# Step two's probabilities scaled on VectorE, and the halving sums of step two put ahead of the first multiply of run 0

## The diff under test

Three things. GpSimd no longer multiplies step 1's `gain` by the inverted sums; VectorE does, between `invert_den(1)` and `split_prob(1)`. Step 1's three late halvings stand ahead of `tower_first(4)`, which is run 0's first `inject`. And on TensorE the second pair's `spread_dx(0, 1)` stands behind `finish(1)`, no longer ahead of it.

```diff
-            def weigh_prob(s):
+            def weigh_exp(s):
 
                 pool.wait_ge(S("s_exp"), s + 1)
+                if s > 0:
+                    pool.wait_ge(S("prob"), s)
                 pool.tensor_tensor(gain, prob[s], rstd[s], ALU.mult).then_inc(S("gain"), 1)
+            def weigh_prob(s):
                 pool.wait_ge(S("gain"), s + 1)
                 pool.wait_ge(S("inv_den"), s + 1)
                 pool.tensor_tensor(by_n(prob[s]), by_n(gain), bcast_n(rden, N), ALU.mult).then_inc(S("prob"), 1)
...
             mean(1, 1)
+            weigh_exp(0)
             weigh_prob(0)
             for c in range(EARLY_HALVES[0]):
                 halve_early(0, c)
-            weigh_prob(1)
+            weigh_exp(1)
...
+            def weigh_prob(s):
+                dve.wait_ge(S("gain"), s + 1)
+                dve.wait_ge(S("inv_den"), s + 1)
+                dve.tensor_tensor(by_n(prob[s]), by_n(gain), bcast_n(rden, N), ALU.mult).then_inc(S("prob"), 1)
...
             invert_den(1)
+            weigh_prob(1)
             split_prob(1)
...
             halve_first(1)
-            tower_first(4)
             halve_v(1, 1)
             halve_v(1, 2)
             halve_v(1, 3)
+            tower_first(4)
             finish(1)
...
             tower_first(6)
             finish(1)
+            tower_first(7)
             tower_rest()
...
         if k == 6:
             spread_dx(0, 0)
+        if k == 7:
             spread_dx(0, 1)
```

More of the change, by code:

```diff
@@ L245, in mean @@
                 pool.tensor_tensor(rf, mean_t[:, 0:T], mean_t[:, T:2 * T], ALU.add).then_inc(S("rf_sum"), 1)
+            def weigh_exp(s):
+                pool.wait_ge(S("s_exp"), s + 1)
+                if s > 0:
+                    pool.wait_ge(S("prob"), s)
+                pool.tensor_tensor(gain, prob[s], rstd[s], ALU.mult).then_inc(S("gain"), 1)
             def weigh_prob(s):
-                pool.wait_ge(S("s_exp"), s + 1)
-                pool.tensor_tensor(gain, prob[s], rstd[s], ALU.mult).then_inc(S("gain"), 1)
                 pool.wait_ge(S("gain"), s + 1)
```

## The program it belongs to

```python
h = tok(x)                                       # stage A, on 32 images of 64x64 pixels, 64 channels
h = h + attn(layernorm(h))                       # stage B: two state-space scans, forward and backward, and a conv
h = h + ffn(layernorm(h))                        # stage C: 16 experts, top 2
# stage A, for every 4x4 patch p (256 a image) with its n = 16 pixels and 8 heads:
attn   = softmax(einsum("bhpd,bhpnd->bhpn", q * scale, k))
aggre  = einsum("bhpn,bhpnd->bhpd", attn, v)
h      = reduce_feats + aggre @ proj_w.T + proj_b
# stage B, one scan (per image, 8 heads, 16 x 16 states):
step: h = h * exp(dt * A) + dt * B * x;  y = sum(h * C)
```

## The kernel as it stood

| | us |
|---|---|
| median of 3 runs (lowest, highest) | 282.86 (282.78, 283.88) |
| the profiled execution | 281.41 |
| its span on the slowest core, core 5 | 279.3 |
| spans of the eight cores | 274.2 to 279.3 |

### One profiled run, no edit

How to read it: one execution, slowest core, us unless ns; L and a number is a source line. 1 busy time by engine, 2 the same in 40 slices (tenths; PEclk the granted TensorE clock), 3 DMA queues, 4 the chain that set the end, 5 groups by cost and what they waited for, 6 DMA issues and landing times.

```text
span 279.3 us, 2655 instructions; the slowest of 8 cores (274.2 to 279.3 us)
## 1 busy us (share of the span) xinstructions
PE 206.1 (74%) x804; PEld 69.9 (25%) x804; DVE 208.5 (75%) x229; ACT 147.4 (53%) x223; POOL 164.9 (59%) x103
## 2 busy tenths in 40 slices
PE   1899987986667575678468784777163899999992
PEld 1443441232123220123111420112000143333330
DVE  0537699793878999999999898899999148645441
ACT  1475662258824967848743697657500075433330
POOL 0019252406311479965799439999864538787871
PEclk9999999999658959599959797598655699999997
DMA  7999400000199537991199905995005443375500
GB/s 137 340 310 333 162 2 0 1 2 1 49 209 231 130 107 173 199 252 40 39 211 234 214 1 128 190 241 138 0 5 123 179 143 118 116 206 176 170 0 20
DMA packets 12146, 37.23 MB, mean 133 GB/s; under 512 B 1348, under 2 KB 3684, under 8 KB 11876
## 3 DMA queue, kind: packets, MB, share of 16 engines
q1 hardware_dynamic: 12132, 37.06, 50.6%
HBM read 34.11 MB, written 1.38 MB: 127 GB/s over the span
## 4 chain that ended last, share of the span: by engine, by line
DVE 33%; PE 28%; issue 10%; DMA 6%; ACT 5%; POOL 3%; POOLq 1%; DVEq 0%; ACTq 0%
DVE arena L1316 10%; DVE psum L1308 7%; PE psum L932 6%; PE psum L923 6%; DMA arena<-dt_rows 5%; PE psum L924 5%; PE psum L857 3%; PE psum L880 2%; DVE arena L470 2%; DVE arena L478 2%; DVE arena L509 1%; DVE arena L453 1%; DMA dt_rows<-arena 1%; DVE arena L1349 1%; PE psum L873 1%
## 5 line engine op out<-in xcount | busy, mean ns | idle before, releaser
L1246 POOL TENSOR_TENSOR arena<-arena 128x1024 f32<-128x1024 f32 (+1 forms) x36 | 75.8, 2118 | 33.6 <-DVE arena L1316 31.1
L1316 DVE TENSOR_TENSOR_SCAN arena<-arena,psum 128x1024 f32<-128x1024 f32 (+1 forms) x36 | 73.3, 2044 | 3.4 <-DVE psum L1308 1.4
L1125 ACT ACTIVATE arena<-arena,neg_a 128x510 f32<-128x510 f32 x64 | 41.8, 709 | 20.6 <-DMA arena<-dt_rows 20.2
L1265 POOL TENSOR_TENSOR arena<-arena 128x512 f32<-128x512 f32 x32 | 40.6, 1272 | 14.7 <-ACT arena L1156 14.7
L1308 DVE TENSOR_TENSOR psum<-psum,arena 128x1024 f32<-128x1024 f32 x32 | 38.8, 1213 | 3.4 <-PE psum L857 2.7
L1156 ACT ACTIVATE arena<-psum 128x512 f32<-128x512 f32 x32 | 19.0, 598 | 39.4 <-PE psum L924 39.3
L1425 DVE TENSOR_TENSOR arena<-psum,arena 128x512 f32<-128x512 f32 x32 | 21.9, 689 | 20.4 <-POOL arena L1265 19.3
L880 PE MATMUL psum<-arena,pack 128*32 128x512 f32 x128 | 27.5, 810 | 8.8 <-POOL arena L1246 8.7
L861 PE MATMUL psum<-arena,rsel 96*128 96x512 bf16 x48 | 16.8, 436 | 20.4 <-DVE arena L1316 20.4
L923 PE MATMUL psum<-arena 128*128 128x512 f16 x64 | 25.5, 398 | 4.7 <-DVE arena L1316 4.7
L924 PE MATMUL psum<-arena 128*128 128x512 f16 x64 | 25.3, 395 | 0.0
(11 more groups left out here) (168 smaller groups left out, 315.4 us busy)
## 6 DMA issues: line engine op xcount, KB each, us to landing
arena<-dt_rows SPq DMA_DIRECT2D x32, 512.0 KB, 7.5
arena<-d_rows SPq DMA_DIRECT2D x14, 512.0 KB, 4.5
arena<-in_xin SPq DMA_DIRECT2D x8, 512.0 KB, 11.3
w_raw<-in_wmoe SPq DMA_DIRECT2D x1, 2048.0 KB, 21.6
arena<-arena SPq DMA_DIRECT2D x12, 128.0 KB, 6.6
pack<-in_params SPq DMA_DIRECT2D x1, 1178.0 KB, 16.9
dt_rows<-arena SPq DMA_DIRECT2D x4, 256.0 KB, 2.0
arena<-d_rows SPq DMA_DIRECT2D x4, 256.0 KB, 3.6
```

The source lines that it names most:

```text
L1125: act.activation(by_seq(wide(t.decay, n, 1))[:, :, 1:T], by_seq(wide(t.landing, n, 1))[:, :, 1:T], ACT.Exp, scale=core.neg_a[:, at:at + 1] ...
L1246: pool.tensor_tensor(part, part, t.cm[r % 2].unsqueeze(1).to_broadcast([128, w, WIDE]), ALU.mult).then_inc(S("ch"), w)
L1265: pool.tensor_tensor(part, part, wide(t.landing, n, 1), ALU.mult).then_inc(S("act_d"), 1)
L1316: dve.tensor_tensor_scan(wide(t.state, n, w), wide(t.decay, n, w), wide(t.dx_bank, n, w), 0.0, ALU.mult, ALU.add)\
```

## Forecast, written ahead of the run

VectorE, nine tenths busy from about 90 to 214 us, was taken as the bound. Part one's 0.87 us plus 0.45 for parts two and three brought `scale(1)` 1.3 us earlier: 282.86 - 1.3, rounded 281.5 us, range 280.1 to 283.0.

## On the chip

Faster: a run takes 0.89% less time than it did.

| | before | changed |
|---|---|---|
| median, us | 282.92 | 280.62 |
| profiled execution, us | 281.41 | 280.71 |
| spans of the eight cores in it, us | 274.2 to 279.3 | 272.8 to 278.7 |

The ratio is 0.9911 with a 95% interval of 0.9886 to 0.9936; measured once more it was 0.9928 [0.9897, 0.9958], with a median of 280.64 us. The medians fell by 2.3 us, where 1.3 were forecast; the ratios put the gain at 2.5 and 2.0 us. A median here is of all executions, while ratios and mean spans leave out slow ones, in which the four cores of one die run over 1% longer at a lower clock or the whole stands over 1.5% above the fastest. The two profiled executions differ by 0.7 us only. That of before was 1.5 us under its median, and that of after stood at its own, which is why the time of a single execution of this kernel says little.

The account below looks back on a forecast made before the run.

Parts of the forecast that it names:

- the new wait: VectorE at `scale(1)` (L1312) would wait some 2 us for ScalarE's root (L1074), replacing two waits that go.
- signs of being wrong: L687 to root under 6 or over 8 us on most cores, first decays after 84 us, or VectorE's later idle growing.
- the way: From the start of `finish(1)`'s matmul (L675, later L687) to the end of ScalarE's root; forecast 6.7 to 7.0 us.
- the main case: Spreading and what follows at opposite TensorE clocks: `scale(1)` at about 89.1 us, 1.3 us earlier; 281.5 us, chance 0.52.
- Part one: Step 1's product on VectorE in 1.22 us; `prob_high` starts at the table load's end, gaining 0.87 us.
- Part two: Halvings ahead of the multiply: `finish(1)`'s matmul starts at 82.25 us and not 86.03, 3.78 us earlier.
- if that were all: VectorE ready for `scale(1)` at 87.0 us instead of 90.42, a gain of 3.4 us without waiting for the root.
- Part three: Six spreading matmuls between `finish(1)`'s matmul and the root delay `scale(1)`, leaving it 1.3 us earlier than 90.42 us.
- All four sums of the way: By TensorE clock: slow spreading, fast rest 6.69 us; the reverse 6.95; all fast 5.42; all slow 8.22.
- Rivals 1 and 2: TensorE from L687 to root: all fast, 280.2 us, chance 0.16; all slow, 283.0 to 283.5 us, chance 0.16.
- The first rival's reason: TensorE's pause between its projections and `spread_prob` would be 0.87 us shorter, in favour of a fast clock throughout.
- The rule on the clock: On TensorE, a shorter pause before spreading favours full clock; a new pause of about 0.9 us may delay the rise.

Follow-up runs that it names:

- product_only: Changed kernel with halvings and spreading matmuls put back as before, leaving only step 1's product on VectorE: 281.32 us, ratio to before 0.9957.
- no_split: Changed kernel with `spread_dx(0, 1)` ahead of `finish(1)` again, product and halvings still changed: 278.36 us, ratio to before 0.9860.
- halvings_only: Kernel before with only the halvings moved ahead of the first multiply; product on GpSimd, all twelve spreading matmuls ahead of `finish(1)`: 280.07 us, ratio 0.9914.
- changed_filled: Changed kernel plus four matmuls of constants in TensorE's pause ahead of the first spreading matmul: 280.40 us, ratio to before 0.9915.
- z_early: Changed kernel with the z projection `project_in(0, "z")` moved into TensorE's pause ahead of the first spreading matmul: 280.24 us, ratio to before 0.9933.

## Looking back

### Why the prediction was right or wrong

**The direction, the range and the new wait** were right: 280.62 us lies in 280.1 to 283.0, and L1312 waits for the root. The size was too small, 1.3 us for 2.3. And one of the forecast's own signs of being wrong came true: the way was to be neither under 6 nor over 8 us on most cores, and six of eight lie outside, four at 5.3 and two at 8.1 us (five and one in the second profile). So the time fell into the range although TensorE's clock, which the main case took to come to the same on every core, did not.

**Part one.** The price (1.22 forecast, 1.23 us measured) and the release at the table load's end were right. So was the gain of 0.87 us at L491; it is 0.85 us on some cores and up to 1.2 on others, where the clock is back at 2.4 GHz for the last four matmuls of `spread_prob` (L650: 0.68 and 0.60 us for two each on core 5, 1.91 us for all four on core 1). The step that failed is the one behind it, that "all of it moves by 0.87": product_only shows 0.17 us left at `scale(1)`. The chain moved, and TensorE's clock did not move with it.

**Part two.** From L491 to L687 it was to be 82.25 - (79.42 - 0.87) = 3.70 us and is 3.79. Right. The 3.4 us, "if that were all", are about what no_split reaches, 3.2 us in the mean, and halvings_only, which lacks the product, reaches 2.6.

**Part three.** All four sums of the way were made from two cores' rows, and three of them are on record as lengths of real cores: 5.42 for 5.33, 6.69 to 6.95 for 6.94 to 7.00, and 8.22 for 8.10 to 8.17. The mixed length was partly luck. It had been added up from either all spreading slow and the rest fast, or the reverse. On core 2 the clock is low through the spreading, L687 (1.22 us) and the second six matmuls (2.59), and high for the z projection (1.03) and what follows. What failed is the choice among them, "I take a mixed case because the two cores come out alike". Two of eight cores had the mixed case, four the fast one and two the slow one. In the mean of eight `scale(1)` came 31.34 - 29.43 = 1.91 us earlier, not 1.3. Rivals 1 and 2 were not rivals of the forecast but its neighbours: they took place beside it, on other cores of the same execution. And that the two cores came out alike before was no sign that the clock hardly matters. On four cores the fast spreading was followed by a pause of 2.44 us and then by the slow way, on three the slow spreading by 1.17 us and the fast way; core 0 had 12.2 us instead of 11.0. The first rival's reason does not hold for the spreading of `dx`: the pause ahead of it did not shrink (2.19 us on core 1 before and after). The one ahead of `spread_prob` did, from 2.56 to 1.71 us.

**The rest of the kernel.** "A gain at `scale(1)` should reach the end whole" is not borne out, but how much is given back stays open. From `scale(1)` to the end it is 181.97 us before and, in the two profiles of the changed kernel, 182.97 and 182.26. Single cores of before differ by more, 181.3 to 184.9 us, and the profiled execution of before was a short one, with a mean span of 276.8 us against 277.3 over the 21. The mean spans are firmer. They gain 1.1 us where `scale(1)` gained 1.9 and 2.3 (changed), 1.5 where it gained 2.6 (halvings_only), but 3.0 of 3.2 (no_split) and 0.16 of 0.17 (product_only). The last sign of being wrong, VectorE's idle time from 90 to 214 us, grew from 6.4 to 8.0 us in the mean of the cores, in both profiles; but with everything 2 us earlier this window also takes in 2 us more of what comes behind. One place where time is lost on core 1 of the changed kernel is run 1's end, where VectorE again waits for TensorE at 1.2 GHz:

```profile
143.13 1.23 DVE L1322 TENSOR_TENSOR psum<-psum,arena 128x1024 f32<-128x1024 f32 x1 [0.70 <-PE psum L874]
...
147.54 1.23 DVE L1322 TENSOR_TENSOR psum<-psum,arena 128x1024 f32<-128x1024 f32 x1 [0.74 <-PE psum L870]
```

On core 5 the two wait 0.16 us at most. That the clock alone makes the later stretch longer on some cores was not tested.

**The sum.** Forecast: 1.3 at `scale(1)`, nothing given back. Measured: 1.91 less 1.00, 0.9 us, between the first two profiles (their executions differ by 0.7 us, 281.41 and 280.71, where the forecast had 280.1), and 277.32 - 276.21 = 1.1 us in the mean span of all. The forecast of 1.3 is near that by two errors that cancel: too little at `scale(1)`, and nothing lost behind it. The time of the launch fell by more, because it follows the slowest core: its span fell from 280.35 to 278.58 us in the mean. Why the slowest core gained 1.8 us and the average core 1.1 stays open. The spread of the eight spans doesn't explain it; their standard deviation went from 1.8 to 2.0 us.

**The rule on the clock.** The Trainium skill, page "TensorE: Matmul & The Clock Gate", section "What's actually happening", has an idle array fall to half its clock and a sustained busy stretch bring it back. The runs agree. On the fall: with the pause of 1.9 to 2.4 us the way takes 5.4 to 5.7 us on seven of eight cores (product_only), with the same pause filled 4.04 on all eight. On the rise: on core 1 of product_only the clock is 0.50 at 80 to 82 us and 1.00 from 84 us, after the twelve spreading matmuls. The pause of 2.18 us in changed_filled and z_early left the clock up at L687 on eleven cores of sixteen, so a pause of this length did not bring the fall every time. The rule was named as cutting both ways and given 0.16 on each side; it should have been followed up by asking, for each pause that the edit makes longer or shorter, which matmuls stand right behind it.

### What to carry to other kernels

When an edit moves waits on an engine that TensorE waits for, list TensorE's pauses before and after and price what stands behind each at both clock levels; here an order that let the waited-for matmul follow straight on earlier work (no_split) was worth 2.3 us more than one that started it 0.64 us sooner. Where the cores of one execution differ in clock, sum the path per core and ask for the share of cores in each case, since the launch takes the slowest. Test the parts of a change apart: here the halvings alone brought as much as the whole change, the product alone gained 0.4%, and the third part, the split, cost 2.3 us.

### What the runs showed of the hardware that I had not expected

A pause of 1.9 to 2.4 us between two stretches of matmuls was followed by half the clock on seven cores of eight (product_only), and four matmuls of 1.03 us in all, put into it, prevented that on all eight. A pause of 2.18 us behind a shorter stretch (six matmuls, 1.47 us) was followed by half the clock on three cores of eight in changed_filled and on two in z_early, and left it up on the others. One kernel in one execution had spans from 272.8 to 278.7 us on its eight cores with the same work on each, and the mean granted clock told them apart: 0.881 on the three shortest, 0.847 on two of the three longest.
